# Two of eight attention products on GpSimd beside VectorE, in the last tile of a two-layer decoder

## Chip, cores and metric

One core of one Trainium2 chip runs the whole kernel in one launch. The metric is the device time of that launch in microseconds (us), the median of the runs shown.

## What is computed

A decoder of two layers on `x` of shape (8, 56, 256), in float32. Each layer adds to `x` a self attention, a cross attention or summary over a context of 8 x 1500 rows, and a feed-forward part, each on a layer norm of `x`. The change lies in the second layer's self attention, which cuts down to this:

```python
seq, batch, hidden = x.shape                       # 8, 56, 256
qkv = x.reshape(-1, hidden) @ weight_qkv.T         # 16 query heads, 4 key/value heads, 16 wide
k = jnp.repeat(k, Q_PER_KV, axis=2)
v = jnp.repeat(v, Q_PER_KV, axis=2)
scores = jnp.einsum('bhqd,bhkd->bhqk', q, k) * scale
scores = jnp.where(causal, scores, -jnp.inf)       # over the 8 outer positions
probs = jax.nn.softmax(scores, axis=-1)
attn = jnp.einsum('bhqk,bhkd->bhqd', probs, v)
x = x + attn @ weight_proj.T
```

It attends over the outer axis of length 8 (the code calls its positions batches, `b`), separately for each of the 56 inner ones. After it come the layer's summary part and its feed-forward part (256 to 1024 to 256, with a rounding and a gelu between), and then the result is stored.

## The kernel before, in words

The 448 tokens are four tiles of `TT` = 112 rows, each of two outer positions, so tile `t` attends to `2t + 2` batches, and the fourth tile (`t` = 3) to all eight. All five engines run lists of instructions written out by hand, one list to an engine, and each engine takes its list strictly in order. Semaphores (`s_...`) carry the dependences. On VectorE the helper `link` (L766) lets each instruction wait for the end of the one before it.

Most of the time goes to the first layer's attention and to the 1500-row context. The tiles' second-layer work is slipped in between, one stage at a time, and what is left of it for tile 3 stands at the end of each list. That end is the place of the change.

On VectorE it runs: `spread(3, ...)` and `total` make the scores of the eight batches, `below(3)` (L1117 and on) masks them and subtracts the maximum, ScalarE takes the exponential (L588), and `weights(3)` (L1136) sums, inverts and scales the weights `p1`, 112 x 128 of them (8 batches x 16 heads). `attend(3, 0, 8)` (L1144) multiplies weights and values: `p1` broadcast over the 16 columns of a head, times `kv1[:, 1]` broadcast over the four query heads that share a value head, into `prod`, 112 x 2048 (the profile calls it `wraw`, since it lies in that buffer). `halve(3, 4)` (L1155) adds the second half of `prod` to the first, `halve(3, 2)` (L1159) halves again, and `gather(3)` (L1162) writes the sum of the last two quarters into `acc` (shown as `xn`). Then come `centre_summary` (L1197 to L1202), the lower clip of the third tile's hidden values `hz[2]` (L1377), `add_proj(3)` (L1166), the moments (L806 to L808), the summary (L1206 to L1214), `add_normalised(3)` (L1184), a second set of moments, the last additions of tiles 0 and 1 (L1218) and `normalise7(3)` (L1189).

On TensorE the list at that place is `hidden_part(0, ...)` and `hidden_part(1, 0)` (L1861, 24 matmuls of 216 ns), `turn_attended(3)` (L1731, the transposes of `acc`), `project_attended(3)` (L1737), `hidden_part(1, 1)`, `hidden_part(2, ...)` (L1861 again, 24 matmuls), `turn_x7(3)` (L1743), then the last tile's feed-forward (L1955 and L1962) and the last addition. ScalarE moves the transposes back to SBUF (L593, L597) and takes the gelu of `hz[2]` (L615).

On GpSimd the list is almost empty: `root(k, t)` (L320 to L323) waits for a variance in `nx` and raises it to the power -0.5 into `rs`, one column for each kind `k` of norm and tile `t`. At the end stand `root(4, 3)`, `root(5, 3)`, `root(6, 3)` and `root(7, 3)`. VectorE's `bn_stats` (L1369) and `centre_summary` share the semaphore `s_sst`.

Of the kernel before, what the change touches and what calls it, by code (L numbers as in the profile page):

```python
# [6 lines left out]
ALU = mybir.AluOpType  # L7
# [8 lines left out]
D = 256  # L16
# [33 lines left out]
def decoder(nc, x, ctx_t, mask, wqk, wvp, wo, hbias, mats, qkv1, proj1, gate, up, down, w1, w2, rows, single, cols,  # L50
            scal, consts, out):
    with ExitStack() as ctx:
# [3 lines left out]
        def sem(name):  # L56
            return ctx.enter_context(nc.semaphore(name))
# [143 lines left out]


        s_x = [sem(f"s_x{t}") for t in range(NT)]; s_const = sem("s_const"); s_scal = sem("s_scal"); s_mats = sem("s_mats")
        s_wff = [sem(f"s_wff{i}") for i in range(3)]; s_late = sem("s_late"); s_small = sem("s_small"); s_bh = sem("s_bh"); s_b2 = sem("s_b2")
        s_w = [sem("s_w0"), sem("s_w1")]; s_wo = [sem("s_wo0"), sem("s_wo1")]; s_wv = [sem("s_wv0"), sem("s_wv1")]
        s_hb = sem("s_hb"); s_wh = sem("s_wh"); s_wl = sem("s_wl"); s_vh = sem("s_vh"); s_vl = sem("s_vl")
        s_ye = sem("s_ye"); s_yed = sem("s_yed"); s_yt = sem("s_yt")
# [8 lines left out]
        s_kp = sem("s_kp"); s_ke = sem("s_ke"); s_vp = sem("s_vp"); s_vue = sem("s_vue")  # L216
        s_qk = sem("s_qk"); s_clip = sem("s_clip"); s_ex = sem("s_ex"); s_pv = sem("s_pv")
        s_wkh = sem("s_wkh"); s_wkv = sem("s_wkv"); s_ch = sem("s_ch"); s_cx = sem("s_cx")
        s_ones = sem("s_ones"); s_kd = sem("s_kd"); s_wm = sem("s_wm")
        s_ce = sem("s_ce"); s_ws = sem("s_ws"); s_wb = sem("s_wb")  # L220

        s_var = [sem(f"s_var{k}") for k in range(KINDS)]; s_rs = [sem(f"s_rs{k}") for k in range(KINDS)]
# [6 lines left out]
        s_sye = sem("s_sye"); s_sub = sem("s_sub"); s_e1 = sem("s_e1"); s_acc = sem("s_acc"); s_aT = sem("s_aT")  # L229
        s_ae = sem("s_ae"); s_pr = sem("s_pr"); s_x4d = sem("s_x4d"); s_x7n = sem("s_x7n"); s_x7t = sem("s_x7t")  # L230
        s_x7e = sem("s_x7e"); s_h = sem("s_h"); s_z = sem("s_z"); s_zl = sem("s_zl"); s_zh = sem("s_zh"); s_z1 = sem("s_z1"); s_hq = sem("s_hq"); s_hg = sem("s_hg")
        s_fo = sem("s_fo"); s_fin = sem("s_fin"); s_sst = sem("s_sst")

        def hidden_count(t, half):
            return {(0, 0): 1, (0, 1): 2, (1, 1): 3, (1, 0): 4, (2, 0): 5, (2, 1): 6}[t, half]
# [72 lines left out]
        @block.gpsimd  # L308
        def _(pool):
            nc.gpsimd.memset(back_and_forth[:, :], -0.99).then_inc(s_init, 1)  # L310
            nc.gpsimd.memset(ones[:, :], 1.0).then_inc(s_init, 1)
            nc.gpsimd.memset(half[:, :], -0.5).then_inc(s_init, 1)
            nc.gpsimd.memset(magic[:, :], MAGIC).then_inc(s_init, 1)
            for i, edge in enumerate((32768.0 - MAGIC, 65535.0, 32767.0)):
                nc.gpsimd.memset(low[:, i:i + 1], edge).then_inc(s_init, 1)

            pool.wait_ge(s_init, 7)

            def root(k, t, n=1):

                a = k * NT + t
                pool.wait_ge(s_var[k], t + n + (k == 0) * (1 + t // 2))
                nc.gpsimd.tensor_tensor(rs[:, a:a + n], nx[:, a:a + n], half[:, 0:n], ALU.pow).then_inc(s_rs[k], 1)  # L323

            root(0, 0, 2)
            root(0, 2, 2)
            pool.wait_ge(s_nb, 1)
            pool.dma_start(scal_sb[:, :], scal.partition_broadcast(P)).then_inc(s_scal, 16)
            pool.dma_start(rows_sb[:, :, :], rows.partition_broadcast(TT)).then_inc(s_scal, 16)
            pool.dma_start(mask_i[:, :, :], mask).then_inc(s_scal, 16)  # L330

            pool.wait_ge(s_s, H0)
            pool.wait_ge(s_o, H0 - 2)
            nc.gpsimd.memset(vu[0][:, :, :, XD:32], 1.0).then_inc(s_ones, 1)
            pool.wait_ge(s_o, H0)
            nc.gpsimd.memset(vu[1][:, :, :, XD:32], 1.0).then_inc(s_ones, 1)

            root(1, 0)

            def roots(t, o):  # L340
                if o == 2:
                    root(2, t)
                    root(3, t)
                if o == 7:
                    root(4, t)
                if o == 11:
                    root(5, t)
                if o == 12:
                    root(6, t)
                if o == 13:  # L350
                    root(7, t)

            for s in range(PAIRS - 2):
                if s in (1, 3, 5):
                    root(1, s // 2 + 1)
                for t in reversed(range(NT)):
                    roots(t, s - 12 * (t + 1))

            root(2, 3)
            root(5, 2)  # L360
            root(3, 3)
            root(6, 2)
            root(7, 2)
            root(4, 3)
            root(5, 3)
            root(6, 3)
            root(7, 3)
# [3 lines left out]
        def _(act):  # L371
# [73 lines left out]
            for h in range(H0 - 1):  # L445
                move_pT(h)
                split_wo(h)
                if 2 <= h < 8:

                    if h > 2:  # L450
                        act.wait_ge(s_abs, h - 2)
                    act.wait_ge(s_wff[(h - 2) // 2], 16)
                    nc.scalar.activation(wabs[:, 0:1024], part(wraw, h - 2), ACT.Abs, accum_out=wsum[:, h - 2:h - 1]).then_inc(s_abs, 1)
                if 8 <= h < 14:

                    if h == 8:
                        act.wait_ge(s_wr, 1)
                        act.wait_ge(s_init, 4)
                    n = (h - 8) // 2
                    nc.scalar.activation(part(wraw, h - 8), part(wraw, h - 8), ACT.Identity, bias=magic[:, :], scale=wscale[:, n:n + 1]).then_inc(s_rnd, 1)  # L460
                if h == 14:
                    move_oT(h)
                exps(h + 1)
                if h < 14:
                    move_oT(h)
                if h == 14:
                    round_up(1)
                if h + 2 < H0:
                    move_qk(h + 2)
                if h + 4 < H0:  # L470
                    split_qk(h + 4)
                if h % 2 == 0 and h // 2 + 2 < H0 // 2:
                    split_v(h // 2 + 2)
                if h == 1:
                    act.wait_ge(s_scal, 48)
                    nc.scalar.activation(kdec[:, 0:1], scal_sb[:, 1:2], ACT.Exp, scale=-1.0).then_inc(s_kd, 1)
                if h == 13:
                    round_up(0)
                    act.wait_ge(s_mats, 32)
                    act.wait_ge(s_v, H0)  # L480
                    nc.scalar.activation(wkv[HI][:, :, :, :], mats_sb[:, WK:WV + 1, :, :], ACT.Copy).then_inc(s_wkh, 1)
                    act.wait_ge(s_init, 3)
                    act.wait_ge(s_small, 16)
                    nc.scalar.activation(minus[:, :], ones[0:2, 0:TT], ACT.Copy, scale=-1.0).then_inc(s_bh, 1)
                    nc.scalar.activation(bias_hi, single_sb[:, :], ACT.Copy).then_inc(s_bh, 1)
            move_pT(H0 - 1)
            split_wo(H0 - 1)

# [274 lines left out]
        def _(dve):  # L763
            chain = [0]

            def link(ins):  # L766

                chain[0] += 1
                ins.then_inc(s_dve, 1)
                dve.wait_ge(s_dve, chain[0])  # L770
# [74 lines left out]
            def prepare(h):  # L845
# [4 lines left out]
                    link(nc.vector.tensor_scalar(top[:, :, :], top[:, :, :], 0.5, ECLIP - 1.0 / ECLIP, ALU.is_gt, ALU.mult))  # L850
                    link(nc.vector.tensor_scalar_add(top[:, :, :], top[:, :, :], 1.0 / ECLIP))
                if h == 4:
                    dve.wait_ge(s_kd, 1)
                    dve.wait_ge(s_init, 3)
                    link(nc.vector.tensor_scalar_add(kdec[:, 1:2], kdec[:, 0:1], 1.0))
                    link(nc.vector.reciprocal(kdec[:, 2:3], kdec[:, 1:2]))
                    link(nc.vector.tensor_tensor_scan(cw[:, :], kdec[:, 2:3].to_broadcast([P, T2]), ones[:, 0:1].to_broadcast([P, T2]), 0.0,
                                                      ALU.mult, ALU.add))
# [48 lines left out]
            for h in range(H0 - 1):  # L907
# [24 lines left out]
                    link(nc.vector.tensor_scalar_mul(wm128[:, :], wmean[:, :], 1.0 / 128))  # L932
                    link(nc.vector.tensor_scalar_mul(wm128[:, 1:2], wm128[:, 1:2], 1.0 / 32))
                prepare(h)
            dve.wait_ge(s_bh, 2)
            nc.vector.scalar_tensor_tensor(out=bias2[:, :], in0=bias_hi.bitcast(F32), scalar=ident[0:2, 1:2], in1=single_sb[:, :],
                                           op0=ALU.mult, op1=ALU.subtract).then_inc(s_b2, 1)
            dve.wait_ge(s_b2, 1)
# [196 lines left out]
            def weights(t):  # L1135

                n = 2 * t + 2
                dve.wait_ge(s_e1, t + 1)
                pv = p1[:, 0:16 * n].rearrange("p (b m) -> p b m", m=16)
                link(nc.vector.tensor_reduce(out=su1[:, :], in_=pv.rearrange("p b m -> p m b"), axis=AX.X, op=ALU.add))  # L1140
                link(nc.vector.reciprocal(ri1[:, :], su1[:, :]))
                link(nc.vector.tensor_tensor(pv, pv, ri1[:, :].unsqueeze(1).to_broadcast([TT, n, 16]), ALU.mult))

            def attend(t, first, end):  # L1144

                n = end - first
                link(nc.vector.tensor_tensor(prod[:, first * D:end * D].rearrange("p (m r d) -> p m r d", r=4, d=16),
                                             p1[:, 16 * first:16 * end].rearrange("p (m r) -> p m r", r=4).unsqueeze(3).to_broadcast([TT, 4 * n, 4, 16]),
                                             kv1[:, 1, first:end, :].rearrange("p b (k d) -> p (b k) d", d=16).unsqueeze(2).to_broadcast([TT, 4 * n, 4, 16]),
                                             ALU.mult))  # L1150
# [217 lines left out]
            dve.wait_ge(s_sy, 4)  # L1368
            nc.vector.bn_stats(st6[:, 6 * NT + 3, :], A1[0:TT, 0:D]).then_inc(s_sst, 1)  # L1369
            weights(3)  # L1370
            attend(3, 0, 8)
            halve(3, 4)
            halve(3, 2)
            gather(3)
# [667 lines left out]
```

## Time and profile before

| what | value |
|---|---|
| median of the 3 runs | 473.52 us (473.44 to 473.57) |
| the profiled execution, its own time | 473.52 us |
| its span | 471.7 us |
| TensorE busy | 456.4 us (97%) |
| VectorE busy | 353.9 us (75%) |
| ScalarE busy | 305.0 us (65%) |
| GpSimd busy | 22.7 us (5%) |
| TensorE's granted clock | full in all 40 slices of the span |

The span is the time from the first to the last instruction in the trace. The launch's own time is 1.8 us longer. A share of busy time is an average over all stages, so for a change in one stage the chain of waits and the timeline of that stage tell more.

### The profile page before, as it was taken

The numbers are of one execution on the slowest core, as the hardware profiler recorded it, in microseconds if no ns is written. First come the engines' busy times: TensorE is split into PE (matmuls) and PEld (weight loads), VectorE is DVE, ScalarE is ACT, GpSimd is POOL, SyncE is SP. The second block draws the span as 40 slices with busy tenths as digits, with TensorE's granted clock in tenths as the row PEclk, the third lists the DMA queues.
The fourth block names the chain that finished last, engine by engine and source line by source line (L and its number), as shares of the span: only waits on it lengthen the run. The fifth ranks groups of instructions, "written<-read, shape, count | busy, mean of one in ns | idle before, by whom it ended". The sixth has DMA issues, their size and how long they took to land.

```text
span 471.7 us, 16296 instructions
## 1 busy us (share of the span) xinstructions
PE 456.4 (97%) x7012; PEld 400.3 (85%) x7018; DVE 353.9 (75%) x762; ACT 305.0 (65%) x582; POOL 22.7 (5%) x46
## 2 busy tenths in 40 slices
PE   7999999999999999999999999999999999898996
PEld 4999999999888998888888889888888888776775
DVE  6676887887855677467876588786698785988893
ACT  4777797778767666667567666666666655636632
POOL 3000000000010100000000011000011000020010
PEclk9999999999999999999999999999999999999999
DMA  6476553110501111221020121111111110000001
GB/s 195 140 252 205 192 176 90 35 45 24 234 8 40 45 48 46 55 83 46 3 75 20 44 54 39 45 47 46 47 46 46 48 47 3 3 1 3 0 1 39
DMA packets 12235, 30.85 MB, mean 65 GB/s; under 512 B 1666, under 2 KB 4867, under 8 KB 11396
## 3 DMA queue, kind: packets, MB, share of 16 engines
q1 hardware_dynamic: 11716, 29.08, 19.4%
q8 instruction: 56, 0.92, 0.8%
q0 software_dynamic: 192, 0.51, 0.4%
q10 hardware_dynamic: 256, 0.23, 0.1%
q14 instruction: 15, 0.12, 0.1%
HBM read 29.35 MB, written 0.46 MB: 63 GB/s over the span
## 4 chain that ended last, share of the span: by engine, by line
PE 76%; DVE 17%; ACT 3%; issue 3%; POOL 0%; DVEq 0%; ACTq 0%; POOLq 0%
PE psb L1509 12%; PE psa L1520 10%; PE psa L1589 9%; PE psa L1429 7%; PE psb L1610 7%; PE psa L1442 4%; PE pst L1451 4%; PE psb L1482 3%; PE psa L1462 2%; PE pst L1675 1%; PE pst L1655 1%; PE psb L1473 1%; DVE whd L1081 1%; DVE shared L1008 1%; DVE scratch L984 1%
## 5 line engine op out<-in xcount | busy, mean ns | idle before, releaser
L1509 PE MATMUL psb<-cx,wkv 128*128 128x500 f32 x276 | 74.8, 406 | 0.0
L1520 PE MATMUL psa<-wkv,cx 128*125 128x256 f32 x528 | 71.6, 284 | 0.0
L1520 PEld LDWEIGHTS psa<-wkv,cx 128*125 128x125 f32 x528 | 66.5, 186 | 1.6
L1509 PEld LDWEIGHTS psb<-cx,wkv 128*128 128x128 f32 x276 | 48.2, 188 | 11.5
L1589 PE MATMUL psa<-qb,kx 32*125 32x112 f32 x1536 | 54.7, 279 | 2.3 <-ACT shared L656 1.1
L1589 PEld LDWEIGHTS psa<-qb,kx 32*125 32x125 f32 x1536 | 46.4, 183 | 6.9 <-issue 3.5
L1008 DVE TENSOR_SCALAR shared<-shared,top 125x896 f32<-125x896 f32 x48 | 30.8, 684 | 24.5 <-ACT shared L656 24.2
L501 ACT ACTIVATE vmem<-psa 125x512 f32<-125x512 f32 x41 | 24.5, 598 | 29.1 <-PE psa L1520 29.1
L1429 PE MATMUL psa<-cx 128*128 128x448 f32 x192 | 43.0, 373 | 0.3 <-ACT cx L392 0.3
L655 ACT ACTIVATE shared<-psa 125x448 f32<-125x448 f32 x24 | 13.1, 545 | 41.4 <-PE psa L1589 41.4
L1429 PEld LDWEIGHTS psa<-cx 128*128 128x128 f32 x192 | 34.9, 188 | 3.4 <-issue 0.8
L1008 DVE TENSOR_SCALAR smem<-smem,top 125x896 f32<-125x896 f32 x46 | 29.4, 682 | 9.7 <-ACT smem L656 9.7
L843 DVE TENSOR_TENSOR cx<-ring,cx 128x1000 fp32r<-128x1000 f32 x24 | 28.7, 1196 | 7.3 <-ACT cx L423 7.2
L323 POOL TENSOR_TENSOR rs<-nx,half 112x1 f32<-112x1 f32 (+1 forms) x30 | 18.4, 614 | 317.0 <-DVE nx L808 311.7
L494 ACT ACTIVATE kx<-psb,cols_sb 128x500 f32<-128x500 f32 x46 | 31.4, 682 | 2.1 <-PE psb L1509 2.1
L984 DVE CUSTOM_DVE_ANT_0 scratch<-ring,cw 128x500 f32<-128x500 f32 x48 | 32.3, 674 | 0.1
L656 ACT ACTIVATE shared<-psa 125x1344 f32<-125x1344 f32 x24 | 30.9, 1288 | 0.0
L407 ACT ACTIVATE shared<-shared,negmax 112x112 f32<-112x112 f32 x64 | 24.1, 378 | 9.9 <-DVE negmax L882 9.9
L656 ACT ACTIVATE smem<-psa 125x1344 f32<-125x1344 f32 x23 | 29.6, 1289 | 0.0
L1442 PE MATMUL psa<-wkv,cx 128*112 128x256 f32 x192 | 25.2, 280 | 0.0
L1442 PEld LDWEIGHTS psa<-wkv,cx 128*112 128x112 f32 x192 | 24.4, 174 | 0.7
L423 ACT ACTIVATE cx<-ring 128x1000 fp32r<-128x1000 f32 x24 | 24.8, 1033 | 0.0
(364 smaller groups left out, 849.5 us busy)
## 6 DMA issues: line engine op xcount, KB each, us to landing
ring<-ctx_t_dram SPq DMA_DIRECT2D x24, 500.0 KB, 3.5
whd<-wqk_dram SPq DMA_DIRECT2D x16, 256.0 KB, 2.7
qb<-wvp_dram SPq DMA_DIRECT2D x8, 256.0 KB, 3.0
whd<-wo_dram SPq DMA_DIRECT2D x16, 128.0 KB, 2.7
wraw<-w_dram SPq DMA_DIRECT2D x2, 1024.0 KB, 5.9
mats_sb<-mats_dram SPq DMA_DIRECT2D x1, 1536.0 KB, 8.5
wraw<-gate_dram SPq DMA_DIRECT2D x1, 1024.0 KB, 6.9
wraw<-up_dram SPq DMA_DIRECT2D x1, 1024.0 KB, 7.5
```

The lines of the kernel that those rows point to most:

```text
L423: nc.scalar.activation(cx[HI][u % 2][:, :, :], ctxs[u % 3], ACT.Copy).then_inc(s_ch, 1)
L494: nc.scalar.activation(kx[u % 2][:, m, :], bank[:, 0:UT], ACT.Identity, bias=cols_sb[:, 1, m:m + 1]).then_inc(s_ke, 1)
L656: nc.scalar.activation(ex[s % 2][:, 1:4, :], psa[0:CT, 1:4, 0:448], ACT.Exp, scale=0.25).then_inc(s_ex, 1)
L843: nc.vector.tensor_tensor(cx[LO][u % 2][:, :, :], ctxs[u % 3], cx[HI][u % 2][:, :, :].bitcast(F32), ALU.subtract).then_inc(s_cx, 1)
L984: nc.vector.tensor_tensor_reduce(out=(wscr if u < B * UPB - 1 else wend)[:, c, :], in0=ctxs[u % 3][:, c, :], in1=cw[:, (u % UPB) * UT:(u % ...
L1008: nc.vector.tensor_scalar(half, half, top[:, pp // 2 // UPB, key:key + 1], 1.0 / ECLIP, ALU.min, ALU.max).then_inc(s_clip, 1)
L1429: last = nc.tensor.matmul(PS[0][:, part, 0:TOK], cq[a][h % 2][:, (c * 2 + part) * P:(c * 2 + part + 1) * P], x0[b][:, c, :], start=(a == b ...
L1442: last = nc.tensor.matmul(A2[0:TT, i * D:(i + 1) * D], x0[b][:, c, t * TT:(t + 1) * TT], wkv[a][:, j % 2, c, :], start=(a == b and c == 0) ...
L1509: last = nc.tensor.matmul(bank[:, 0:UT], wkv[a][:, 0, c, m * P:(m + 1) * P], cx[b][u % 2][:, c, :], start=(a == b and c == 0), stop=(a == ...
L1520: last = nc.tensor.matmul(bank[0:CT, t * D:(t + 1) * D], cx[b][u % 2][:, c, a0:a0 + CT], wkv[a][:, 1, c, :], start=(a == b and c == 0), st ...
L1589: last = nc.tensor.matmul(psa[0:CT, g, t * 224 + c * 112:t * 224 + (c + 1) * 112], kx[u % 2][32 * g:32 * g + 32, c, a0:a0 + CT], qb[32 * g ...
L1610: last = nc.tensor.matmul(pvb[32 * i:32 * i + 32, q * S:(q + 1) * S], vu[u % 2][:, 2 * r + t, 4 * q + i, :], ex[pp % 2][:, g, a0:a0 + S], ...
```

## The change

In tile 3 alone, GpSimd makes the products of batches 0 and 1, as two instructions of 112 x 256, and VectorE makes those of batches 2 to 7, as one of 112 x 1536. `weights(3)` now raises `s_sst` with its last instruction, and both engines wait for it. VectorE waits for both GpSimd instructions (`s_share`) before `halve(3, 4)`. The semaphores `s_bh` and `s_kd` are merged into `s_side`, raised three times in ScalarE's order.

```diff
@@ gpsimd
             root(4, 3)
+            pool.wait_ge(s_sst, 2)
+            for b in range(2):
+                nc.gpsimd.tensor_tensor(prod[:, b * D:(b + 1) * D].rearrange("p (m r d) -> p m r d", r=4, d=16),
+                                        p1[:, 16 * b:16 * b + 16].rearrange("p (m r) -> p m r", r=4).unsqueeze(3).to_broadcast([TT, 4, 4, 16]),
+                                        kv1[:, 1, b, :].rearrange("p (k d) -> p k d", d=16).unsqueeze(2).to_broadcast([TT, 4, 4, 16]),
+                                        ALU.mult).then_inc(s_share, 1)
             root(5, 3)
@@ vector, weights(t)
-                link(nc.vector.tensor_tensor(pv, pv, ri1[:, :].unsqueeze(1).to_broadcast([TT, n, 16]), ALU.mult))
+                scaled = nc.vector.tensor_tensor(pv, pv, ri1[:, :].unsqueeze(1).to_broadcast([TT, n, 16]), ALU.mult)
+                if t == 3:
+                    scaled.then_inc(s_sst, 1)
+                    dve.wait_ge(s_sst, 2)
+                else:
+                    link(scaled)
@@ vector, the end
             weights(3)
-            attend(3, 0, 8)
+            attend(3, 2, 8)
+            dve.wait_ge(s_share, 2)
             halve(3, 4)
@@ scalar and vector, the merged semaphore
-                    nc.scalar.activation(kdec[:, 0:1], scal_sb[:, 1:2], ACT.Exp, scale=-1.0).then_inc(s_kd, 1)
+                    nc.scalar.activation(kdec[:, 0:1], scal_sb[:, 1:2], ACT.Exp, scale=-1.0).then_inc(s_side, 1)
-                    dve.wait_ge(s_kd, 1)
+                    dve.wait_ge(s_side, 1)
-            dve.wait_ge(s_bh, 2)
+            dve.wait_ge(s_side, 3)
```

VectorE's list at the attention of tile 3, first as it was and then as it is now. `p1` are the weights, `kv1` the keys and values, `wraw` the products.

```order
L1142 TENSOR_TENSOR p1<-p1,ri1 112x128 [waits s_dve]
L1147 TENSOR_TENSOR wraw<-p1,kv1 112x2048 [waits s_dve]
L1155 TENSOR_TENSOR wraw<-wraw 112x1024 [waits s_dve]
L1159 TENSOR_TENSOR wraw<-wraw 112x512 [waits s_dve]
L1162 TENSOR_TENSOR xn<-wraw 112x256 [waits s_dve]
```

```order
L1148 TENSOR_TENSOR p1<-p1,ri1 112x128 [waits s_dve]
L1158 TENSOR_TENSOR wraw<-p1,kv1 112x1536 [waits s_sst]
L1166 TENSOR_TENSOR wraw<-wraw 112x1024 [waits s_share,s_dve]
L1170 TENSOR_TENSOR wraw<-wraw 112x512 [waits s_dve]
L1173 TENSOR_TENSOR xn<-wraw 112x256 [waits s_dve]
```

The product is a quarter shorter, and the first addition behind it also waits for GpSimd's `s_share`.

GpSimd's list from `root(6, 2)` on, first as it was and then as it is now:

```order
L323 TENSOR_TENSOR rs<-nx,half 112x1 [waits s_var6]
L323 TENSOR_TENSOR rs<-nx,half 112x1 [waits s_var7]
L323 TENSOR_TENSOR rs<-nx,half 112x1 [waits s_var4]
L323 TENSOR_TENSOR rs<-nx,half 112x1 [waits s_var5]
L323 TENSOR_TENSOR rs<-nx,half 112x1 [waits s_var6]
```

```order
L323 TENSOR_TENSOR rs<-nx,half 112x1 [waits s_var4]
L367 TENSOR_TENSOR wraw<-p1,kv1 112x256 [waits s_sst]
L367 TENSOR_TENSOR wraw<-p1,kv1 112x256
L323 TENSOR_TENSOR rs<-nx,half 112x1 [waits s_var5]
L323 TENSOR_TENSOR rs<-nx,half 112x1 [waits s_var6]
```

Two products stand between `root(4, 3)` and `root(5, 3)`. The lists of TensorE, ScalarE and SyncE keep their order.

## Rows read from the trace of the kernel before

**Rows 1.** The page: busy time by engine, and the chain's shares by engine

```profile
PE 456.4 (97%) x7012; PEld 400.3 (85%) x7018; DVE 353.9 (75%) x762; ACT 305.0 (65%) x582; POOL 22.7 (5%) x46
...
PE 76%; DVE 17%; ACT 3%; issue 3%; POOL 0%; DVEq 0%; ACTq 0%; POOLq 0%
```

**Rows 2.** The chain that ended last, end of the span: start us, us, what

```profile
447.45 3.46 PE psb L1861 x16
450.91 1.73 PE psa L1861 x8
452.63 0.04 issue
452.67 0.42 PE pst L1731 x2
...
460.36 0.42 DVE wraw L1189
...
460.82 0.43 PE pst L1743 x2
```

**Rows 3.** The waits of TensorE's weight loads, 447 to 453 us: for, by, us, times, longest

```profile
PEld pst L1731 <- DVE xn L1162: 0.5, 1, 0.5
```

**Rows 4.** The timeline of VectorE, tile 3's attention: start us, us, what

```profile
447.55 0.29 DVE L1142 TENSOR_TENSOR p<-p,ri 112x128 f32<-112x128 f32 x1
447.88 2.29 DVE L1147 TENSOR_TENSOR wraw<-p,kv 112x2048 f32<-112x2048 f32 x1
450.20 1.23 DVE L1155 TENSOR_TENSOR wraw<-wraw 112x1024 f32<-112x1024 f32 x1
...
452.19 0.42 DVE L1162 TENSOR_TENSOR xn<-wraw 112x256 f32<-112x256 f32 x1
...
453.90 0.63 DVE L1377 TENSOR_SCALAR kx<-kx 128x896 f32<-128x896 f32 x1
454.68 0.42 DVE L1166 TENSOR_TENSOR xs<-xs,pst 112x256 f32<-112x256 f32 x1 [0.16 <-PE pst L1737]
```

**Rows 5.** The timeline of GpSimd, whole span

```profile
0.77 0.20 POOL L311 MEMSET ones<- 128x128 f32 x1
...
4.88 0.70 POOL L323 TENSOR_TENSOR rs<-nx,half 112x2 f32<-112x2 f32 x1 [3.74 <-DVE nx L788]
...
121.10 0.95 POOL L334 MEMSET vmem<- 125x1024 f32 x1 [111.91 <-PE psa L1462]
...
274.56 0.71 POOL L323 TENSOR_TENSOR rs<-nx,half 112x1 f32<-112x1 f32 x1 [1.52 <-DVE nx L808]
...
284.71 0.54 POOL L323 TENSOR_TENSOR rs<-nx,half 112x1 f32<-112x1 f32 x1 [1.33 <-DVE nx L808]
...
456.05 0.65 POOL L323 TENSOR_TENSOR rs<-nx,half 112x1 f32<-112x1 f32 x1 [18.08 <-DVE nx L808]
457.53 0.71 POOL L323 TENSOR_TENSOR rs<-nx,half 112x1 f32<-112x1 f32 x1 [0.82 <-DVE nx L1212]
```

**Rows 6.** The timeline of VectorE beside four GpSimd powers of rows 5

```profile
274.39 0.47 DVE L1179 SCALAR_TENSOR_TENSOR wraw<-wraw,mv,rows_sb 112x256 f32<-112x256 f32 x1
...
284.55 0.47 DVE L1040 SCALAR_TENSOR_TENSOR xn<-pst,mv,rows_sb 112x256 f32<-112x256 f32 x1
...
455.89 0.42 DVE L1206 CUSTOM_DVE_ANT_0 wraw<-xs,sysb 112x256 f32<-112x256 f32 x1
...
457.18 0.27 DVE L1212 TENSOR_SCALAR nx<-qs,rs 112x1 f32<-112x1 f32 x1
457.37 0.47 DVE L1213 SCALAR_TENSOR_TENSOR wraw<-wraw,rs,q 112x256 f32<-112x256 f32 x1
```

**Rows 7.** The timelines of ScalarE and TensorE behind the clip of hz[2]

```profile
454.62 0.95 ACT L615 ACTIVATE kx<-kx 128x896 f32<-128x896 f32 x1 [1.14 <-DVE kx L1377]
...
456.21 3.62 PE L1861 MATMUL psa<-wraw,kx 128*112 128x256 f32 x16
460.82 0.41 PE L1743 MATMUL pst<-cst,wraw 112*128 112x112 f32 x2 [1.00 <-DVE wraw L1189]
```

More of the change, by code:

```diff
@@ L203, in decoder @@
         s_x = [sem(f"s_x{t}") for t in range(NT)]; s_const = sem("s_const"); s_scal = sem("s_scal"); s_mats = sem("s_mats")
-        s_wff = [sem(f"s_wff{i}") for i in range(3)]; s_late = sem("s_late"); s_small = sem("s_small"); s_bh = sem("s_bh"); s_b2 = sem("s_b2")
+        s_wff = [sem(f"s_wff{i}") for i in range(3)]; s_late = sem("s_late"); s_small = sem("s_small"); s_side = sem("s_side"); s_b2 = sem("s_b2")
         s_w = [sem("s_w0"), sem("s_w1")]; s_wo = [sem("s_wo0"), sem("s_wo1")]; s_wv = [sem("s_wv0"), sem("s_wv1")]
@@ L218, in decoder @@
         s_wkh = sem("s_wkh"); s_wkv = sem("s_wkv"); s_ch = sem("s_ch"); s_cx = sem("s_cx")
-        s_ones = sem("s_ones"); s_kd = sem("s_kd"); s_wm = sem("s_wm")
+        s_ones = sem("s_ones"); s_wm = sem("s_wm")
         s_ce = sem("s_ce"); s_ws = sem("s_ws"); s_wb = sem("s_wb")
@@ L231, in decoder @@
         s_x7e = sem("s_x7e"); s_h = sem("s_h"); s_z = sem("s_z"); s_zl = sem("s_zl"); s_zh = sem("s_zh"); s_z1 = sem("s_z1"); s_hq = sem("s_hq"); s_hg = sem("s_hg")
-        s_fo = sem("s_fo"); s_fin = sem("s_fin"); s_sst = sem("s_sst")
+        s_fo = sem("s_fo"); s_fin = sem("s_fin"); s_sst = sem("s_sst"); s_share = sem("s_share")
         def hidden_count(t, half):
@@ L483, in _ @@
                     act.wait_ge(s_small, 16)
-                    nc.scalar.activation(minus[:, :], ones[0:2, 0:TT], ACT.Copy, scale=-1.0).then_inc(s_bh, 1)
-                    nc.scalar.activation(bias_hi, single_sb[:, :], ACT.Copy).then_inc(s_bh, 1)
+                    nc.scalar.activation(minus[:, :], ones[0:2, 0:TT], ACT.Copy, scale=-1.0).then_inc(s_side, 1)
+                    nc.scalar.activation(bias_hi, single_sb[:, :], ACT.Copy).then_inc(s_side, 1)
             move_pT(H0 - 1)
```

## The prediction, made before the changed kernel ran

> **What bounds the kernel now.** I read the page first. TensorE is busy for 97% of the span, VectorE for 75%, GpSimd for 5%, and three quarters of the chain of waits that ended last lie on TensorE [rows 1]. Those are averages, and the change touches one place of some 5 us, so the end of that chain says more. There TensorE works through 24 matmuls without a gap until 452.63, then turns `acc` at 452.67, and from that the chain runs through VectorE to `normalise7(3)` at 460.36 and back to TensorE at 460.82 [rows 2]. The timeline of VectorE has `acc` ready at 452.19 + 0.42 = 452.61 [rows 4]. So two things end together: TensorE is free at 452.63, and the data are there at 452.61. The weight load of the transposes is booked as waiting for `acc` [rows 3]. The reader is to see that this is a tie. An earlier `acc` finds TensorE busy and gains nothing to speak of, while a later one moves everything behind it.
>
> That everything moves can be checked in three places. `add_proj(3)` starts 0.02 us after TensorE's projection and had waited for it [rows 4]. The clip of `hz[2]` stands behind `acc` on VectorE as well: 453.90, then the gelu 454.62 to 455.57, then the matmuls that need it at 456.21 [rows 4, 7]. All of these shift by the same amount, since the 8 matmuls ahead of them stand behind `acc` too. And TensorE waits 1.00 us for `normalise7(3)` [rows 7], which shifts with the rest. A delay of `acc` is neither absorbed nor made larger before the end.
>
> **The change, part by part.**
>
> VectorE's product becomes shorter. 2048 columns take 2.29 us, 1024 columns of the addition behind it 1.23 us [rows 4]. That is 1.035 ns a column, so 1536 columns take 1.23 + 512 x 1.035 ns = 1.76 us. Started at 447.88 it ends at 449.64, where the old one ended at 450.17 and the addition began at 450.20. This saves 0.53 us on VectorE. By itself it is worth nothing, by the tie above.
>
> GpSimd is released by the same instruction. It ends at 447.55 + 0.29 = 447.84, and VectorE resumes at 447.88 [rows 4]. GpSimd's hop from VectorE is 0.08 us (457.18 + 0.27 = 457.45, then 457.53) [rows 5, 6], so it starts at about 447.92, while VectorE already streams.
>
> Do they run side by side? The powers that GpSimd takes are the only rows that answer. With a VectorE instruction beside it that reads one tensor from PSUM, a power takes 0.54 us, and it ends at 285.25, 0.23 us after that instruction's end at 285.02 [rows 5, 6]. Beside one that reads two tensors from SBUF it takes longer, and always so that it ends the same distance behind: 275.27 after 274.86, 456.70 after 456.31, 458.24 after 457.84, that is 0.41, 0.39 and 0.40 us, for durations of 0.71, 0.65 and 0.71 [rows 5, 6]. I read it as a block: GpSimd reads nothing until VectorE's two-input instruction is over, and then needs 0.40 us. VectorE's product is of this kind (`p1` and `kv1`, both in SBUF), and so it should hold GpSimd off until 449.64. The Trainium skill says the same in stronger words (SBUF — State Buffer, "Who interferes with whom"): a VectorE instruction with two SBUF inputs contends with a GpSimd one that reads SBUF, and the second to issue waits for the whole of the first. By that rule too the two engines' shares add up instead of overlapping.
>
> What do the products cost behind the block? The power of two columns takes 0.70 us, that of one 0.54 [rows 5], so a power costs 0.16 a column, and 0.24 us of the 0.40 is left as the fixed end of an instruction. A column of a product is in no row. From the fills of 1024 and 128 columns, 0.95 and 0.20 us [rows 5], a column that is only written costs 0.84 ns. A product reads two and writes one. If reads take turns and the write runs beside them it is 1.67 ns, if all three take turns 2.5 ns. I take the middle, 2.1 ns, so 256 columns stream in 0.54 us. The lower end is one pass, 0.21 us, the upper three, 0.64 us. The power's 0.16 us a column is the nearest row of the same operation class, but it would make a product 41 us long, and a power is a far longer calculation than a multiply, so I keep that end out of the range. Between the two instructions the second one's start-up may show. It is at least 0 and at most the 0.38 us that a power has besides its column, and I take 0.2.
>
> By the Trainium skill (GPSIMD Engine Reference, 3.1 Elementwise) a two-input GpSimd instruction needs some 2.6 cycles a column at 1.2 GHz, measured as 4497 ns for 2048 columns. By that page the product would stream in 0.56 us, an estimate, and the sum below would be 1.04 instead of 1.00 us.
>
> Sum: 449.64 + 0.54 + 0.2 + 0.54 + 0.24 = 451.16, plus VectorE's hop of 0.04, is 451.20. The first addition began at 450.20, so `acc` and all behind it come 1.00 us later. The lower end is 449.64 + 0.21 + 0 + 0.21 + 0.24 + 0.04 = 450.34, which is +0.14. The upper is 449.64 + 0.64 + 0.38 + 0.64 + 0.24 + 0.04 = 451.58, which is +1.38. Who gets the port first hardly matters: if GpSimd did, its first product would end its reads at 447.92 + 0.14 + 0.54 = 448.60, VectorE would run until 450.36, and the second product would be done at 451.14.
>
> The rest costs nothing. The merged semaphore is raised in the first layer and in ScalarE's own order, as both were. `root(5, 3)`, now queued behind the products on GpSimd, is not due until its variance comes behind `acc`. TensorE, ScalarE and the DMA queues keep their lists. The profiled execution took 473.52 us, as the median of the runs did, so the sum stands on it: 473.52 + 1.00 = 474.5 us.
>
> **The rivals.**
>
> *The block does not last, and they do overlap (not slower).* The rows show blocks of under 0.2 us (274.56 + 0.14 to 274.86, for one), behind 256-column instructions. If GpSimd's reads got through between VectorE's, as two engines on separate data might, the products would end at 447.92 + 0.14 + 0.54 + 0.2 + 0.54 + 0.24 = 449.58, just ahead of VectorE's own 449.64. It decides at 450.17: up to there a share that is done costs nothing. Then `acc` is 0.5 us early, TensorE is still busy until 452.63, and the time stays at 473.5. For it speaks that nothing in the trace overlaps the engines for long. Against it are three ends within 0.02 us of one another. Chance 0.17.
>
> *The products are dearer than a plain stream.* They read `p1` with each value repeated 16 times and `kv1` in runs of 16, and no GpSimd row has such a pattern. At twice 2.5 ns, 1.28 us each, the addition would start at 449.64 + 1.28 + 0.2 + 1.28 + 0.24 + 0.04 = 452.68, so +2.5 us, 476.0. Nothing in the trace speaks for it but the absence of a row. Chance 0.07.
>
> *The tie is none, and VectorE was the bound.* TensorE's ends are modelled. If it could turn `acc` sooner and the shares also overlapped, up to 0.53 us would be gained, 473.0. The chain shows 24 matmuls in 5.2 us at the same rate as elsewhere, which leaves no room. Chance 0.03.
>
> **How the numbers follow.** The forecast, a block with the products behind it, has 0.73. The predicted time is its sum, 474.5 us. A measurement of this kernel tells about 0.2%, 0.95 us, from no change, and the sum lies just beyond that. Of the forecast's span from +0.14 to +1.38 us, I give 0.45 to more than 0.95 us and 0.28 to less. With the dear products slower is 0.52, with the overlap the same is 0.45, and faster is 0.03. The range goes from 473.4, which takes in the overlap, to 475.4, which takes in the upper end of the sum with half a microsecond beyond it for the pattern. It leaves out the gain and most of the dear case. The forecast's own range is 473.7 to 474.9 us.
>
> **What the profile after would show.** VectorE's product at 1.76 us. GpSimd's first product from about 447.9 with a duration near 2.5 us, most of it waiting, and its end about 0.8 us behind VectorE's. A new idle of about 1.5 us on VectorE before the 1024-column addition, released by GpSimd, and a gap of 1.0 us on TensorE before the transposes of `acc`, where there was none. I am wrong about the block if the first GpSimd product ends before VectorE's does or if VectorE's product grows. I am wrong about the size if the idle differs. I am wrong about the tie if the end of the kernel moves by another amount than that first addition.

## The result, and the profile after

| what | before | after |
|---|---|---|
| median of 20 runs | 473.53 us | 474.25 us |
| ratio | | 1.0015, 95% interval 1.0009 to 1.0021 |
| the profiled execution | 473.52 us | 474.21 us |
| its span | 471.7 us | 472.2 us |

The changed kernel takes 0.72 us more, a difference that the interval places between 0.4 and 1.0 us: slower, and clear of noise, but by less than the 0.2% (0.95 us) that the prediction took as the least that a measurement tells. The sum had said 1.00 us.

Not all of the 0.72 us lies between the first and the last instruction. The table has 474.21 - 472.2 = 2.0 us outside the span for the changed kernel and 473.52 - 471.7 = 1.8 us for the one before. Run by run it is the same: 1.95 to 2.04 us in the 20 runs of the changed kernel, 1.76 to 1.89 in the 88 runs of the kernel before that stand beside the experiments. So nearly 0.2 us of the difference lies outside the span. The spans alone differ by 0.6 us (472.27 against 471.65 on average), and that is the part which the timelines below explain.

The page after, busy time by engine. GpSimd has 2.9 us more, VectorE only 0.5 us less [rows 1].

```profile
PE 456.1 (97%) x7012; PEld 399.9 (85%) x7018; DVE 353.4 (75%) x762; ACT 305.3 (65%) x582; POOL 25.6 (5%) x48
```

The timeline of VectorE after, at the place of [rows 4] (start us, us, what, and the idle before it with its releaser):

```profile
447.47 0.29 DVE L1148 TENSOR_TENSOR p<-p,ri 112x128 f32<-112x128 f32 x1
447.79 1.76 DVE L1158 TENSOR_TENSOR wraw<-p,kv 112x1536 f32<-112x1536 f32 x1
450.71 1.23 DVE L1166 TENSOR_TENSOR wraw<-wraw 112x1024 f32<-112x1024 f32 x1 [1.16 <-POOL wraw L367]
...
452.69 0.42 DVE L1173 TENSOR_TENSOR xn<-wraw 112x256 f32<-112x256 f32 x1
```

And GpSimd's two products, first together in its timeline, then by their line, where the three numbers are the shortest, median and longest duration in ns:

```profile
447.84 2.77 POOL L367 TENSOR_TENSOR wraw<-p,kv 112x256 f32<-112x256 f32 x2 [9.96 <-DVE p L1148]
```

```profile
L367 POOL TENSOR_TENSOR wraw<-p,kv x2: 612/1404/2195, 447.8 to 450.0; 112x256 f32<-112x256 f32 x2
```

What to see: the same instruction takes 2.195 us the first time and 0.612 the second. The first starts at 447.84 beside VectorE's product, which ends at 447.79 + 1.76 = 449.55. GpSimd's is over at 450.04, 0.49 us behind it. The second is over at 450.61. VectorE, ready at 449.55, stands still for 1.16 us. From the last scaling of the weights to the addition it is 450.71 - 447.47 = 3.24 us, against 450.20 - 447.55 = 2.65 us before [rows 4]: +0.59 us.

TensorE's timeline after:

```profile
450.66 1.89 PE L1873 MATMUL psa<-wraw,qb 128*112 128x256 f32 x8
453.17 0.41 PE L1743 MATMUL pst<-cst,xn 112*128 112x112 f32 x2 [0.63 <-DVE xn L1173]
...
461.34 0.41 PE L1755 MATMUL pst<-cst,wraw 112*128 112x112 f32 x2 [1.01 <-DVE wraw L1200]
```

It now waits 0.63 us for the attended sum, where it had gone on without a gap, and the wait of 1.01 us later on is as it was [rows 7].

### The profile page after: what moved, and what is told of

It is laid out like the page before. It is cut to its first block, busy times and chain, and to the rows that moved or that the text cites. A ratio compares the mean times of both kernels' runs of the same rounds, so it can differ in the third digit from the quotient of the medians.

```text
span 472.2 us, 16299 instructions
## 1 busy us (share of the span) xinstructions
PE 456.1 (97%) x7012; PEld 399.9 (85%) x7018; DVE 353.4 (75%) x762; ACT 305.3 (65%) x582; POOL 25.6 (5%) x48
## 4 chain that ended last, share of the span: by engine, by line
PE 72%; DVE 19%; issue 3%; ACT 3%; POOL 1%; DMA 1%; DVEq 0%; ACTq 0%
PE psb L1521 12%; PE psa L1532 10%; PE psa L1601 9%; PE psa L1441 7%; PE psb L1622 7%; PE psa L1454 4%; PE pst L1463 4%; PE psb L1494 3%; PE psa L1474 2%; PE pst L1687 1%; PE pst L1667 1%; PE psb L1485 1%; DVE whd L1087 1%; DVE shared L1014 1%; DVE scratch L990 1%
```

## The experiments

The theory, "block": GpSimd's product reads nothing while VectorE's two-input product runs, so the shares add up. Its companion, "tie": an earlier attended sum is worth nothing, a later one its full delay. Against them stand three rivals. "Slow": the 2.2 us are GpSimd's own work or a first-run cost; "hand-over": releasing and awaiting GpSimd is what costs. And "VectorE was the bound": an earlier sum would be a gain. All edits but the last are made to the changed kernel. Each time stands beside runs of the kernel before on the same chip, 473.45, 473.44 and 473.45 us in the three groups.

**Leave GpSimd's share out** (e1_left_out).

```diff
-            pool.wait_ge(s_sst, 2)
-            for b in range(2):
-                nc.gpsimd.tensor_tensor(...)
@@ vector
             attend(3, 2, 8)
-            dve.wait_ge(s_share, 2)
```

> Leaves out the products of batches 0 and 1 altogether: GpSimd multiplies nothing, VectorE multiplies batches 2 to 7 and adds what lies in the buffer. Theory 'tie': the attended sum comes about 0.5 us earlier than in the kernel before, TensorE is still at its 24 matmuls, so the time is that of the kernel before, 473.5 us (within 0.1). Rival 'VectorE was the bound': 0.5 us is gained, 473.0 us.

Measured 473.21 us, ratio 0.9995 (0.9986 to 1.0004): no gain that the interval tells from none, though the addition begins 0.53 us earlier.

```profile
449.61 1.23 DVE L1160 TENSOR_TENSOR wraw<-wraw 112x1024 f32<-112x1024 f32 x1
...
451.60 0.42 DVE L1167 TENSOR_TENSOR xn<-wraw 112x256 f32<-112x256 f32 x1
...
450.68 1.89 PE L1866 MATMUL psa<-wraw,qb 128*112 128x256 f32 x8
452.41 0.36 PE L1736 MATMUL pst<-cst,xn 112*128 112x112 f32 x2
...
452.20 0.36 PEld L1736 LDWEIGHTS pst<-cst,xn 112*128 112x128 f32 x2
```

In this trace of VectorE, then TensorE, then its weight loads (PEld), the sum is there at 452.02 and TensorE turns it at 452.41, 1.73 us after its 8 matmuls began. Before it was 1.93 us (452.67 - 450.74). So 0.2 us are gained in the trace: the transposes' weight load, which had waited for the data [rows 3], now begins at 452.20, under the matmuls. The rest of the half microsecond goes to waiting for TensorE.

**GpSimd first, VectorE's product behind it** (e2_pool_first).

```diff
-            attend(3, 2, 8)
             dve.wait_ge(s_share, 2)
+            attend(3, 2, 8)
```

> VectorE waits for both of GpSimd's products before it starts its own. Theory 'block' (the first product's 2.2 us are mostly waiting for VectorE's product): alone, the two take about 0.7 + 0.6 us, VectorE's product then runs 1.76 us, and the first addition starts about 3.1 us after the weights are ready, 0.2 us later than in the changed kernel (2.95 us): 474.4 us. Rival 'slow' (the 2.2 us are GpSimd's own work or a first-run cost, and nothing blocks): the two still take 2.8 us and VectorE's product comes behind them, 4.6 us, 476.0 us.

Measured 474.39 us, ratio 1.0021 (1.0013 to 1.0030). The products' line, then the two timelines:

```profile
L367 POOL TENSOR_TENSOR wraw<-p,kv x2: 616/617/618, 447.7 to 448.3; 112x256 f32<-112x256 f32 x2
```

```profile
447.36 0.29 DVE L1148 TENSOR_TENSOR p<-p,ri 112x128 f32<-112x128 f32 x1
449.03 1.76 DVE L1158 TENSOR_TENSOR wraw<-p,kv 112x1536 f32<-112x1536 f32 x1 [1.38 <-POOL wraw L367]
450.82 1.22 DVE L1166 TENSOR_TENSOR wraw<-wraw 112x1024 f32<-112x1024 f32 x1
...
447.73 1.20 POOL L367 TENSOR_TENSOR wraw<-p,kv 112x256 f32<-112x256 f32 x2 [9.95 <-DVE p L1148]
```

With nothing beside them both products take 0.617 us, so 2.195 - 0.617 = 1.58 us of the first one's time in the changed kernel were waiting. "Slow" is out. Laid fully end to end, the shares cost 3.46 us to the addition, against 3.24 when started together: what looks like running side by side saves 0.22 us. Of these 0.14 us are the start of GpSimd's first product (both take 1.20 us alone, and end 1.06 us behind VectorE's product in the changed kernel), and 0.08 us are the hand-over that is no longer waited for.

**Write instead of read** (e3_fill).

```diff
-                nc.gpsimd.tensor_tensor(...)
+                nc.gpsimd.memset(prod[:, b * D:(b + 1) * D], 0.0).then_inc(s_share, 1)
```

> Leaves out the products of batches 0 and 1: GpSimd writes zeros over their 112x256 places instead, released and waited for as the products were. A fill reads nothing. Theory 'block' of reads: both fills are done about 0.6 us after the weights, VectorE's product still takes 1.76 us, nothing waits, and by the tie the time is 473.5 us. Rival 'hand-over' (releasing and awaiting GpSimd costs as such, or any GpSimd work is held off): the addition still starts over 0.3 us behind VectorE's product, 474.0 us or more.

Measured 473.36 us, ratio 0.9997 (0.9988 to 1.0006), the time of e1_left_out and of the kernel before.

```profile
447.97 1.76 DVE L1155 TENSOR_TENSOR wraw<-p,kv 112x1536 f32<-112x1536 f32 x1
449.76 1.23 DVE L1163 TENSOR_TENSOR wraw<-wraw 112x1024 f32<-112x1024 f32 x1
...
448.00 0.56 POOL L367 MEMSET wraw<- 112x256 f32 x2 [9.92 <-DVE p L1145]
```

The fills ran inside VectorE's product, done at 448.56, and the addition followed 0.03 us behind that product with the same waits in the program. So the wait in the program is not what costs. A fill only writes, into the same columns as the products did, so, as far as a fill shows, what VectorE holds up is GpSimd's reading and not its writing.

**One instruction for both** (e6_merged).

```diff
-            for b in range(2):
-                nc.gpsimd.tensor_tensor(...)
+            nc.gpsimd.tensor_tensor(prod[:, 0:2 * D].rearrange("p (m r d) -> p m r d", r=4, d=16),
+                                    p1[:, 0:32].rearrange("p (m r) -> p m r", r=4).unsqueeze(3).to_broadcast([TT, 8, 4, 16]),
+                                    kv1[:, 1, 0:2, :].rearrange("p b (k d) -> p (b k) d", d=16).unsqueeze(2).to_broadcast([TT, 8, 4, 16]),
+                                    ALU.mult).then_inc(s_share, 2)
```

> GpSimd makes both products in one instruction of 112x512. If the 0.58 us of the second product are mostly start-up and a column costs about 1 ns, the one instruction ends about 0.75 us behind VectorE's product instead of 1.07: 0.3 us faster than the changed kernel, 473.9 to 474.0 us. If a column costs 2.1 ns, as I had it, it ends where the two did, 1.05 to 1.1 us behind: 474.2 us.

Measured 474.02 us, ratio 1.0013 (1.0004 to 1.0021), between the two expectations.

```profile
447.59 1.76 DVE L1157 TENSOR_TENSOR wraw<-p,kv 112x1536 f32<-112x1536 f32 x1
450.37 1.23 DVE L1165 TENSOR_TENSOR wraw<-wraw 112x1024 f32<-112x1024 f32 x1 [1.02 <-POOL wraw L366]
...
447.70 2.56 POOL L366 TENSOR_TENSOR wraw<-p,kv 112x512 f32<-112x512 f32 x1 [10.02 <-DVE p L1147]
```

It ends at 450.26, 0.91 us behind VectorE's product (449.35), where 256 columns ended 0.49 behind. 256 columns more cost 0.42 us, about 1.65 ns each. That leaves 0.07 us of the first product's 0.49 as fixed, and 0.585 - 0.42 = 0.16 us as the start-up that a second instruction shows (0.585 is the start-to-start distance of two products with nothing in their way, the 1.20 us of e2_pool_first less the last one's 0.617).

**One batch, and four** (e4_one, e5_four).

```diff
-            for b in range(2):
+            for b in range(1):        # e5_four: range(4)
@@ vector
-            attend(3, 2, 8)
-            dve.wait_ge(s_share, 2)
+            attend(3, 1, 8)           # e5_four: attend(3, 4, 8), s_share 4
+            dve.wait_ge(s_share, 1)
```

> GpSimd makes the product of batch 0 alone, VectorE those of batches 1 to 7 (112x1792). Theory 'block': VectorE's product takes 2.02 us, GpSimd's ends 0.49 us behind it and the addition starts 0.09 us later, 2.60 us after the product began, against 2.32 before and 2.92 in the changed kernel: +0.28 us, 473.7 us. Rival 'overlap after a first cost' (only the first GpSimd product is dear, whatever VectorE does): its 2.2 us end 0.2 us behind VectorE's product, and the time is that of the kernel before, 473.5 us.

> GpSimd makes the products of batches 0 to 3, VectorE those of 4 to 7 (112x1024). Theory 'block': VectorE's product takes 1.23 us, then 0.49 + 3 x 0.585 + 0.09 us until the addition, 3.57 us after the product began, against 2.32 before: +1.25 us, 474.7 us. Without a block the four would take 2.4 us from the start and the addition would begin at +0.15 us, 473.6 us.

Measured 473.70 us, ratio 1.0006 (0.9997 to 1.0015), and 474.94 us, 1.0030 (1.0019 to 1.0042). The first block is of e4_one, the two behind it of e5_four.

```profile
447.58 2.03 DVE L1158 TENSOR_TENSOR wraw<-p,kv 112x1792 f32<-112x1792 f32 x1
450.18 1.23 DVE L1166 TENSOR_TENSOR wraw<-wraw 112x1024 f32<-112x1024 f32 x1 [0.58 <-POOL wraw L367]
...
447.62 2.46 POOL L367 TENSOR_TENSOR wraw<-p,kv 112x256 f32<-112x256 f32 x1 [9.95 <-DVE p L1148]
```

```profile
447.89 1.22 DVE L1158 TENSOR_TENSOR wraw<-p,kv 112x1024 f32<-112x1024 f32 x1
451.43 1.22 DVE L1166 TENSOR_TENSOR wraw<-wraw 112x1024 f32<-112x1024 f32 x1 [2.31 <-POOL wraw L367]
```

```profile
447.94 1.66 POOL L367 TENSOR_TENSOR wraw<-p,kv 112x256 f32<-112x256 f32 x1 [9.95 <-DVE p L1148]
```

This is the plainest sight of the block. GpSimd's first product, the same instruction, takes 2.46, 2.20 and 1.66 us as VectorE's beside it takes 2.03, 1.76 and 1.22, and alone 0.62. The additions begin 2.60 and 3.54 us after the product does; 2.60 and 3.57 had been expected. The single batch excludes that only a first GpSimd product is dear: that would have left the addition at about 2.3 us.

**Plain operands** (e7_plain), which makes the products of other data.

```diff
-                nc.gpsimd.tensor_tensor(...)
+                nc.gpsimd.tensor_tensor(prod[:, b * D:(b + 1) * D], rows_sb[:, 2, :], rows_sb[:, 3, :],
+                                        ALU.mult).then_inc(s_share, 1)
```

> GpSimd's two products take two plain rows of 256 columns from another buffer instead of the repeated weights and the values, so they are of other data. If the repeated patterns cost something, each product is shorter than 0.58 us and the time lies between 473.5 and 474.2 us. If a column costs the same whatever the pattern, start-to-start of the two is 0.58 us again and the time is that of the changed kernel, 474.2 us, with the same 2.2 us for the first one by the block.

Measured 474.45 us, ratio 1.0019 (1.0010 to 1.0028). Neither expectation was met: plain operands are dearer.

```profile
L367 POOL TENSOR_TENSOR wraw<-rows_sb x2: 719/1509/2299, 447.9 to 450.2; 112x256 f32<-112x256 f32 x2
```

0.719 us against 0.612: the changed kernel's repeated operands made its products cheaper, not dearer. The first product, 2.299 us, is held off as before, though GpSimd here reads none of the data that VectorE reads. So the block does not come from both engines reading the same tensors.

**Free TensorE for the early sum** (e8_tie): e1_left_out's edit, and

```diff
-            hidden_part(1, 0)
+            hidden_part(1, 0, (0, 3))
             turn_attended(3)
             keep_warm(1)
             project_attended(3)
+            hidden_part(1, 0, (3, 4))
             hidden_part(1, 1)
```

> Leaves out the products of batches 0 and 1, as e1_left_out did, and moves the last matmul (0.43 us) of the 8-record group in front of TensorE's transposes behind project_attended(3). Theory 'tie': TensorE is now free when the early sum comes, so the 0.5 us that e1_left_out could not show appear: 473.0 us or a little less, 0.3 to 0.5 us under e1_left_out. If the early sum is worth nothing for another reason, 473.2 us as there.

Measured 472.93 us, ratio 0.9990 (0.9981 to 0.9999), 0.28 us under e1_left_out's median, just short of the 0.3 to 0.5 us that were expected. The sum is ready at 451.93 and is turned at 451.99, and the later wait shrinks from 1.00 to 0.57 us for the moved matmul:

```profile
451.51 0.42 DVE L1167 TENSOR_TENSOR xn<-wraw 112x256 f32<-112x256 f32 x1
...
451.99 0.41 PE L1736 MATMUL pst<-cst,xn 112*128 112x112 f32 x2
...
460.15 0.41 PE L1748 MATMUL pst<-cst,wraw 112*128 112x112 f32 x2 [0.57 <-DVE wraw L1194]
```

**The share beside a reduction** (e9_scores, e10_scores_order, e11_pe_only). If the block is of two-input instructions, the place for GpSimd's share is beside a `tensor_reduce`. Six batches' scores are reduced while GpSimd multiplies queries and keys of the other two. In e9_scores one TensorE matmul is moved as in e8_tie, in e10_scores_order it is not, and e11_pe_only is the kernel before with the moved matmul alone. Of the edit of e9_scores, without the moved matmul and the restored semaphore of the weights:

```diff
-            spread(3, 0, 6, T1[0:TT, 0:D])
+            spread(3, 2, 6, T1[0:TT, 0:D])
             dve.wait_ge(s_kve, 7)
             spread(3, 6, 8, T1[0:TT, 0:D])     # raises s_share
-            total(3, 0, 8)
+            total(3, 2, 8)
+            dve.wait_ge(s_share, 4)
+            total(3, 0, 2)
@@ scalar, behind move_xbe(3)
+            act.wait_ge(s_share, 1)
+            nc.scalar.activation(q1[:, :], T1[0:TT, 0:D], ACT.Copy).then_inc(s_share, 1)
@@ gpsimd
-            pool.wait_ge(s_sst, 2)
+            pool.wait_ge(s_share, 2)
             for b in range(2):                 # q1 times kv1[:, 0, b, :]
@@ vector
-            attend(3, 2, 8)
-            dve.wait_ge(s_share, 2)
+            attend(3, 0, 8)
```

> The whole computation. The share moves from the weights' product to the scores' product: GpSimd multiplies queries and keys of batches 0 and 1, from a copy of the queries that ScalarE makes, while VectorE sums the other six batches' scores in a reduction, which reads one tensor. The attention product is VectorE's alone again, and one TensorE matmul is moved behind project_attended(3) as in e8_tie. Theory 'block': a one-input reduction does not hold GpSimd off, its two products take 1.2 us and end before VectorE's 1.76 us reduction, VectorE saves 0.53 us and pays some 0.1 us for the extra instruction, and the moved matmul lets TensorE use it: 473.1 us, 0.4 us under the kernel before. Rival 'any two engines block': the products end 1.1 us behind the reduction, and the time is 474 us or more.

> As e9_scores, but with TensorE's list as it was. By the tie the earlier sum waits for TensorE: at most the 0.2 us of the hidden weight load are gained, 473.3 us.

> The kernel before with nothing but the one TensorE matmul moved behind project_attended(3). The attended sum is not earlier, so by the tie seen from its other side nothing is gained, 473.5 us (within 0.1). If the moved matmul alone gave e9_scores its time, it would show here.

Measured 473.52 us (ratio 1.0000, 0.9992 to 1.0009), 473.56 us (1.0002, 0.9993 to 1.0011) and 473.48 us (1.0000, 0.9991 to 1.0009): none differs from the kernel before. The rival of e9_scores (GpSimd held off here too, 474 us or more) fell, but so did its gain of 0.4 us. Its VectorE, GpSimd and ScalarE at that place:

```profile
442.42 1.75 DVE L1123 TENSOR_REDUCE s<-wraw 112x96 f32<-112x1536 f32 x1
444.48 0.69 DVE L1123 TENSOR_REDUCE s<-wraw 112x32 f32<-112x512 f32 x1 [0.30 <-POOL wraw L367]
...
442.95 1.42 POOL L367 TENSOR_TENSOR wraw<-q,kv 112x256 f32<-112x256 f32 x2 [5.13 <-ACT q L733]
...
442.49 0.38 ACT L733 ACTIVATE q<-pst 112x256 f32<-112x256 f32 x1
```

```profile
L367 POOL TENSOR_TENSOR wraw<-q,kv x2: 721/728/736, 443.0 to 443.7; 112x256 f32<-112x256 f32 x2
```

Beside the reduction, which ends at 444.17, neither product is stretched: both took 0.72 to 0.74 us, as the second one of e7_plain did with nothing beside it. The mechanism holds, the arithmetic did not. The products take 1.42 us and not 1.2, like those of e7_plain, and they start 0.53 us after the reduction, behind ScalarE's copy of the queries. So the second one ends at 444.37, 0.20 us behind the reduction, VectorE waits 0.30 us, and the split reduction costs 1.75 + 0.69 - 2.29 = 0.15 us more and one more gap. Of the 0.53 us saved 0.06 are left: from the first product of scores to the first addition 450.00 - 440.41 = 9.59 us, against 450.20 - 440.55 = 9.65 before. The spans of e9_scores and e10_scores_order are 0.1 us shorter than those of the kernel before, and the time outside the span is nearly 0.2 us longer, so that nothing is left.

TensorE in e11_pe_only, the control of e8_tie:

```profile
452.55 0.41 PE L1731 MATMUL pst<-cst,xn 112*128 112x112 f32 x2 [0.47 <-DVE xn L1162]
```

TensorE is free 0.47 us before the sum is there and turns it 5.12 us after the last scaling of the weights began (452.55 - 447.43), as it did in the kernel before (452.67 - 447.55). So the moved matmul gains nothing by itself.

## Why the prediction came out as it did

**The tie** held. It had two sides: e5_four shows that a late sum costs in full (+1.21 us at the addition, 453.90 against 452.67 at TensorE, 1.2 us in the span), e1_left_out and e3_fill that an early one earns little, and e8_tie with e11_pe_only that this is TensorE's order. The early side was put at "nothing to speak of" and is 0.2 us in the trace of e1_left_out, where the weight load is hidden under the matmuls.

**The block** held, with the place and the sign as forecast. It had rested on three ends 0.39 to 0.41 us behind short instructions; it now rests on waits of 1.0 to 1.8 us. The Trainium skill (SBUF — State Buffer, "Who interferes with whom") says of a VectorE instruction with two SBUF inputs that it contends with a GpSimd one that reads SBUF and not with one that only writes it. The runs here agree with both halves: a product is held off for the whole instruction (2.195 against 0.617 us), a fill is not (0.56 us for two, inside 1.76).

**The size** is where it failed. The step is the price of the products behind the block, 0.54 + 0.2 + 0.54 + 0.24 = 1.52 us. Measured it is 0.42 + 0.16 + 0.42 + 0.07 = 1.07 us. The columns cost about 1.65 ns and not 2.1. That is the number of the lower of the two ends that I averaged (1.67, two reads in turn and the write beside them), but no run shows that reads take turns, and that plain operands cost more speaks against so simple a rule. And the fixed end is 0.07 us, not the 0.24 that was taken from the powers. The power's second column had been priced at 0.16 us and the first taken to cost as much; the runs here do not show how a power's 0.40 us are made up. With the hop from GpSimd to VectorE at 0.1 us instead of 0.04, the addition came 0.59 us late in the trace instead of 1.00. The signs that the prediction named say the same: the first product ends 0.49 us behind VectorE's instead of 0.8, VectorE stands idle for 1.16 us instead of 1.5, and TensorE waits 0.63 us instead of 1.0. By the Trainium skill (GPSIMD Engine Reference, 3.1 Elementwise) the estimate was 0.56 us of streaming for each product, higher still than the 0.42 measured; with the plain operands of e7_plain the ends of the two products lie 0.68 us apart against 0.57 in the changed kernel, and less the same 0.16 us of start-up that would be 0.52 us, nearer to it.

**What the sum left out.** The prediction moved the whole launch by the delay of the sum and put every other term at nothing ("The rest costs nothing"). Within the span that is right: the additions that begin 0.59 us late in the changed kernel, 0.81 in e2_pool_first, 0.28 in e4_one, 1.21 in e5_four and 0.81 in e7_plain lengthen the span by 0.6, 0.8, 0.3, 1.2 and 0.8 us. But outside the span the changed kernel, e2_pool_first, e3_fill, e5_four, e6_merged, e7_plain, e9_scores and e10_scores_order spend 1.99 to 2.08 us (medians), while the kernel before, e1_left_out, e4_one, e8_tie and e11_pe_only spend 1.80 to 1.84. That is why e5_four is 1.50 us slower for a sum 1.21 us late, and e3_fill 0.15 us slower than e1_left_out with the same span. The cause stays open: fills show it as products do, and one product of 512 columns does while one of 256 does not. For the prediction it was luck. Its price was 0.4 us too high, this term was missing, and the measured 0.72 us lies nearer to its 1.00 than the mechanism's own 0.59 does.

**The chances.** 0.52 was laid on slower by over 0.2%, 0.45 on less. With 0.15% it fell to the second, but not by the rival that had been named for it: the engines did not overlap. The forecast's lower part, given 0.28, was the case. Of the rivals the dear pattern is refuted with its sign turned, and the overlap is refuted, as is VectorE as the bound. The line of 0.2% was drawn too far out as well: the interval is 0.06% to either side in the result and 0.09% in most of the experiments.

## What to carry to other kernels

Before a share of work goes to GpSimd, look at what VectorE does beside it: if both read two SBUF tensors, the times add, as they did here, and GpSimd's part counts at its own slower rate (0.585 us a batch against VectorE's 0.265). Beside a reduction, or when GpSimd only filled, they did overlap. And before either, ask who waits for the result: an engine whose list goes on until the same moment turns a gain into a wait, and that list must be changed together with the share.

## What the hardware showed that was not expected

GpSimd's product of 256 columns takes 0.612 to 0.618 us when one input repeats each value 16 times, and 0.719 to 0.736 us when neither repeats neighbouring values (e7_plain, e9_scores). Two fills of 256 columns take 0.56 us. In the cheaper product the other input is repeated as well, in blocks of 16 columns. Which of the two patterns makes it cheaper, and why, no run shows.

The block is not only one of two-input instructions. In the trace of the kernel before, VectorE and then GpSimd:

```profile
437.16 0.41 DVE L1189 TENSOR_SCALAR scratch<-xs,mv,rs 112x256 f32<-112x256 f32 x1
...
437.32 0.64 POOL L323 TENSOR_TENSOR rs<-nx,half 112x1 f32<-112x1 f32 x1 [1.29 <-DVE nx L808]
```

This `tensor_scalar` reads one tensor of 256 columns, besides two single columns, and the power beside it takes 0.64 us instead of 0.54 and ends 0.39 us behind it (437.96 against 437.57), as it does behind the instructions of [rows 6] with two tensors. No experiment tested it, but a `tensor_scalar` is not to be taken for a safe neighbour as the reduction was.
